# Two streams of an eight-layer network: from two passes in turn to alternating main parts on shared PSUM banks

**Profile.** How to read it: one execution, slowest core, us unless ns; L and a number is a source line. 1 busy time by engine, 2 the same in 40 slices (tenths; PEclk the granted TensorE clock), 3 DMA queues, 4 the chain that set the end, 5 groups by cost and what they waited for, 6 DMA issues and landing times. The chain is left out here.

```text
span 1337.8 us, 18539 instructions
## 1 busy us (share of the span) xinstructions
PE 898.2 (67%) x6840; PEld 593.9 (44%) x6840; DVE 844.8 (63%) x1864; ACT 501.1 (37%) x1064; POOL 161.6 (12%) x194
## 2 busy tenths in 40 slices
PE   3775886784677767364857767867748676864657
PEld 1234355563265344353633442745535442543545
DVE  6774536626644769978378635646365456798865
ACT  1642130152323248755335312121414131786442
POOL 0441001010420000000006300010213100000000
PEclk7795886986786787555778758968959778875558
DMA  6000000000000000000000000000000000000000
GB/s 212 1 1 0 1 1 0 2 2 1 0 1 1 1 1 0 1 0 1 1 6 0 1 1 0 1 1 1 2 1 0 1 0 1 0 1 1 1 0 6
DMA packets 3004, 8.59 MB, mean 6 GB/s; under 512 B 1593, under 2 KB 1593, under 8 KB 2721
## 3 DMA queue, kind: packets, MB, share of 16 engines
q1 hardware_dynamic: 2914, 7.41, 1.8%
HBM read 7.08 MB, written 0.34 MB: 6 GB/s over the span
## 5 line engine op out<-in xcount | busy, mean ns | idle before, releaser
L464 PE MATMUL banks<-p_embed,xn 82*64 82x82 f32 x112 | 21.1, 344 | 116.1 <-DVE xn L411 116.1
L2423 PE MATMUL banks<-attn_diag,attn_e 82*82 82x82 f32 x512 | 68.9, 316 | 39.4 <-DVE attn_z L2665 20.8
L2423 PEld LDWEIGHTS banks<-attn_diag,attn_e 82*82 82x82 f32 x512 | 63.7, 226 | 51.8 <-issue 29.5
L2437 PE MATMUL banks<-attn_frac,attn_vals 82*64 82x82 f32 x512 | 42.5, 349 | 59.0 <-DVE attn_frac L2700 59.0
L1655 ACT ACTIVATE ffn_probs<-banks 82x984 f32<-82x984 f32 x40 | 37.3, 982 | 103.9 <-PE banks L1544 103.9
L444 POOL TENSOR_TENSOR ffn_sums<-ffn_sums,neg_half 82x4 f32<-82x4 f32 x20 | 19.8, 1004 | 412.4 <-DVE ffn_sums L407 412.4
L464 PEld LDWEIGHTS banks<-p_embed,xn 82*64 82x64 f32 x112 | 12.8, 159 | 123.0 <-DVE xn L411 123.0
L544 POOL TENSOR_TENSOR mamba_drive<-mamba_spread_b,mamba_dtx 128x328 f32<-128x328 f32 x64 | 57.0, 898 | 70.0 <-DVE mamba_dtx L768 36.2
L2437 PEld LDWEIGHTS banks<-attn_frac,attn_vals 82*64 82x64 f32 x512 | 35.9, 224 | 66.5 <-DVE attn_frac L2700 33.3
L832 DVE TENSOR_TENSOR_SCAN mamba_state<-banks,mamba_drive 128x328 f32<-128x328 f32 x64 | 53.3, 832 | 14.5 <-issue 7.8
L1587 DVE TENSOR_REDUCE ffn_maxima<-banks 82x4 f32<-82x328 f32 x80 | 47.9, 660 | 15.5 <-PE banks L1555 15.5
(11 more groups left out here) (438 smaller groups left out, 2424.5 us busy)
## 6 DMA issues: line engine op xcount, KB each, us to landing
p_rest<-p_rest_dram SPq DMA_DIRECT2D x1, 2476.0 KB
low<-p_low_rest_dram SPq DMA_DIRECT2D x1, 1524.5 KB
patches<-p_patches_dram SPq DMA_DIRECT2D x3, 288.0 KB, 3.5
p_pairs<-p_pairs_dram SPq DMA_DIRECT2D x1, 514.0 KB
p_scan<-p_scan_dram SPq DMA_DIRECT2D x1, 419.5 KB
p_narrow_rest<-p_narrow_rest_dram SPq DMA_DIRECT2D x1, 381.0 KB
h<-p_text_dram SPq DMA_DIRECT2D x2, 164.0 KB
out_dram<-h SPq DMA_DIRECT2D x4, 82.0 KB
```

The lines of the kernel that those rows point to most:

```text
L464: last = pe.transpose(w.psum[bank][0:f, u * TP:(u + 1) * TP], src[:, u, :], w.ident[0:TP, 0:TP])
L2423: last = pe.matmul(ps[4 + par][0:TP, (2 * c + t) * TP:(2 * c + t + 1) * TP], e[:, i, par, c, t * TP:(t + 1) * TP], diag[:, j % 2, 2 * par ...
L2437: last = pe.matmul(ps[6 + tile % 2][par * D:(par + 1) * D, 0:TP], vals[:, 2 * (tile // 2) + t, hd * D:(hd + 1) * D], frac[:, j % STEPS, pa ...
```

**Old kernel.**

- time, median of 3 runs: 1338.7 us (1337.39 to 1339.54)
- profiled execution, span: 1337.8 us
- TensorE (PE) busy: 898.2 us, 67%
- VectorE (DVE) busy: 844.8 us, 63%
- ScalarE (ACT) busy: 501.1 us, 37%
- GpSimd (POOL) busy: 161.6 us, 12%
- TensorE weight loads (PEld): 593.9 us, 44%
- instructions: 18539

**Reference program.**

```python
h = concat([tok(x), txt], axis=1)              # [8, 164, 64]
h = h + mamba(layernorm(h))                    # scan, out projection, layernorm, 2-layer GELU net, layernorm
h = h + moe0(layernorm(h))                     # 8 experts, gate of the best one
h = h + attn1(layernorm(h))                    # 8 heads, kernel features, causal, output over its denominator
h = h + ffn1(layernorm(h))                     # 4x4 softmax heads, gate, layernorm, 2 small matmuls, layernorm, gate
h = h + attn2(layernorm(h))                    # linear attention, instance norm of k and v
h = h + ffn2(layernorm(h))                     # softmax attention + RMS norm + 8 SwiGLU experts, top 2
h = h + attn3(layernorm(h))                    # 8 heads, filtered scores, softmax, a * (sin * exp + cos), a @ v
h = h + ffn3(layernorm(h))                     # 8 GELU experts, top 2
```

**Patch.** Each pass becomes a stream with its own `h`, `xn`, `xT`, and one PSUM bank of its own (banks 6 and 7) for heads and tails. The mains of both streams share banks 0 to 5 and one region of memory. A main is entered only when TensorE, ScalarE and VectorE have left the main before it; the order is mamba of stream 0, mamba of stream 1, ffn0 of stream 0, and so on. ffn2 is cut in two layers, attention with its router as tail (2a) and the experts (2b).

Every engine program is now a generator that yields after a step. For each engine a fixed table of counts says how many steps of stream 0, then of stream 1, come next in its instruction stream. The all-engine barriers between layers are gone, semaphores are cleared by SyncE in the background, and the constants made from weights once (`fold`) move into the first ffn0. The filler matmuls (`keep_busy`) of attn1 are dropped, its output goes to two banks instead of four, and the first group of mamba's out projection and norm, which ran between steps of the scan, moves behind the scan. The diff, cut to its core:

```diff
+class Stream:
+    def __init__(self, nc, w, s):
+        self.s, self.side = s, w.psum[6 + s]
...
+        self.h = w.hs[s]
+        self.xT, self.xn = sb("xT", [128, GROUPS, COLS]), sb("xn", [TP, NT, D])
...
+class Layer:
...
+        self.main, self.side = w.memory.main(name), w.memory.side(name, st.s)
+        self.nth = 2 * self.k + st.s
...
+    def enter(self, eng):
+        if self.nth:
+            for left in self.w.left.values():
+                eng.wait_ge(left, self.nth)
+
+    def leave(self, eng, engine, last, value):
+        eng.wait_ge(last, value)
+        eng.sem_inc(self.w.left[engine], 1)
...
+def head_tensor(pe, w, st, xn_ready, turned, xT_ready):
+    for g in range(GROUPS):
+        pe.wait_ge(xn_ready, g + 1)
+        if g:
+            pe.wait_ge(xT_ready, g)
+        turn_tokens(pe, w, st.side, tiles(st.xn, g)).then_inc(turned, 1)
+        yield
...
-                if t == QG + 4:
-                    out_proj(0)
-            pe.wait_ge(b_ready, Q)
-            pe.wait_ge(scanned, Q)
-            turn_mix(0)
...
+        layer.leave(pe, "tensor", y_sum, Q)
+        for g in range(GROUPS):
+            pe.wait_ge(y_ready, GROUPS)
+            if g:
+                pe.wait_ge(mix_read, g)
+            for u in range(U):
+                o = S[0:TP, u * D:(u + 1) * D]
...
-                    if b:
-                        pe.wait_ge(o_read, 2 * (b - 1) + t + 1)
                     for hd in range(8):
-                        o = ps[4 + 2 * t + hd // 4][0:TP, (hd % 4) * (D + 1):(hd % 4 + 1) * (D + 1)]
...
+                if b or t:
+                    pe.wait_ge(o_read, 2 * b + t)
+                for hd in range(8):
+                    o = ps[4 + hd // 4][0:TP, (hd % 4) * (D + 1):(hd % 4 + 1) * (D + 1)]
...
+def lane(st, engine, eng):
+    for layer in st.layers:
+        programs = {"tensor": layer.tensor, "scalar": layer.scalar, "vector": layer.vector, "gpsimd": layer.gpsimd}
+        yield from programs[engine](eng)
+
+def take_turns(turns, lanes):
+    for i, count in enumerate(turns):
+        for _ in range(count):
+            next(lanes[i % PASSES])
+    for rest in lanes:
+        for _ in rest:
+            pass
+
+TURNS = {
+    "tensor": (
+        6, 2, 103, 2, 1, 2, 2, 1, 3, 2, 1, 1, 1, 34, 1, 2, 1, 63, 2, 2, 3, 1, 2, 1, 2, 1, 1, 1, 1, 1, 1, 1, 5,
...
+LAYERS = [mamba, ffn0, attn1, ffn1, attn2, ffn2a, ffn2b, attn3, ffn3]
...
-            for layer in LAYERS:
-                new = layer(nc, d, w)
...
+        @block.tensor
+        def _(pe):
+            take_turns(TURNS["tensor"], [lane(st, "tensor", pe) for st in w.streams])
```

More of the change, by code:

```diff
@@ L338, in begin @@
     return sems
[L341 to L393, removed]
@@ L401, in normalize @@
 def normalize(dve, steps, groups, eps, var_ready, rstd_ready, base, centre=True, ready=None, again=0.0):
-    squared_rows(dve, steps, [t[0:4] for t in groups], centre)
+    yield from squared_rows(dve, steps, [t[0:4] for t in groups], centre)
     f, back = groups[0][0].shape[2], len(groups) - 1
@@ new lines, in scalar @@
+    def scalar(act):
+        layer.begin(act)
+        yield from head_scalar(act, st, turned, xT_ready)
+        layer.enter(act)
+        if st.s == 0:
+            yield from fold_scalar(act, w, vo_done, vo_copied)
+        for g in range(GROUPS):
+            for c in range(2):
+                act.wait_ge(h_ps, 2 * g + c + 1)
+                w.tables.use(act, "gelu_and_others")
+                act.activation(hid[:, g, c, :], ps[2 * g + c][:, 0:COLS], ACT.Gelu).then_inc(hid_ready, 1)
+                yield
+        for g in range(GROUPS):
+            act.wait_ge(z_ready, g + 1)
+            w.tables.use(act, "exp_and_others", "natural_log_exp_and_others")
+            act.activation(tiles(ex, g), tiles(z, g), ACT.Exp).then_inc(ex_ready, 1)
+            yield
+        layer.leave(act, "scalar", ex_ready, GROUPS)
+        layer.end(act, "scalar")
+        yield
@@ new lines, in attn1, with gpsimd @@
+    s_ps, probs_ready, o_ps, o_read, summed = sem("s_ps", "probs_ready", "o_ps", "o_read", "summed")
+    ps = w.psum
+    def gpsimd(pool):
+        layer.begin(pool)
+        yield from head_gpsimd(pool, w, st, var_ready, rstd_ready)
+        if st.s == 0:
+            pool.wait_ge(rstd_ready, GROUPS)
+            layer.enter(pool)
+            pool.memset(vals[:, :, :, D:D + 1], 1.0).then_inc(ones_ready, 1)
+            layer.end(pool, "gpsimd", ones_ready, 1)
+        else:
+            layer.end(pool, "gpsimd", rstd_ready, GROUPS)
+        yield
@@ new lines, in ffn1 @@
+    layer = Layer(nc, w, st, "ffn1")
+    sb, own, sem = layer.main, layer.side, layer.sem
+    xn, xT, squares, S = st.xn, st.xT, st.squares, st.side
+    sxT = sb("sxT", [128, GROUPS, COLS])
+    sx = sb("sx", [TP, NT, D])
+    vals = sb("vals", [TP, NT, 4, 32])
+    den = sb("den", [TP, 2, 16])
+    nonzero, ov = own("nonzero", [TP, NT, D]), own("ov", [TP, NT, 256])
+    ovT = own("ovT", [128, 2, GROUPS, COLS])
+    gs = own("gs", [TP, NT, 16])
+    gstat = own("gstat", [TP, NT, 4])
+    mixed = own("mixed", [TP, NT, D])
@@ new lines, in heads_norm @@
+                v_step.did(dve.tensor_tensor(rows4(end, g), rows4(end, g), each(bias[:, :], R), ALU.add))
+                yield
+        yield from heads_norm(mixed, f_n, f_g, 1, w.f1_ln_g, w.f1_ln_b)
+        for g in range(GROUPS):
+            wait_back(v_step, dve, GROUPS - 1)
+            v_step.did(dve.tensor_scalar(tiles(f_nz, g), tiles(f_g, g), 0.0, None, ALU.not_equal))
+            yield
+        v_step.wait(dve)
+        dve.wait_ge(p_ps, 1)
+        for g in range(GROUPS):
+            dve.scalar_tensor_tensor(out=tiles(hx, g), in0=in_tokens(S, g), scalar=0.0, in1=tiles(f_nz, g),
+                                     op0=ALU.max, op1=ALU.mult).then_inc(t_in, 1)
+            yield
@@ new lines, in vector @@
+        dve.wait_ge(p_ps, 2)
+        for g in range(GROUPS):
+            v_step.did(dve.tensor_tensor(tiles(mixed, g), in_tokens(S, g), tiles(f_nz, g), ALU.mult))
+            yield
+        for g in range(GROUPS):
+            wait_back(v_step, dve, GROUPS - 1)
+            v_step.did(dve.tensor_tensor(tiles(mixed, g), tiles(mixed, g), tiles(f_g, g), ALU.add))
+            yield
+        v_step.wait(dve)
+        yield from heads_norm(mixed, mixed, f_g, 2, w.f1_fn_g, w.f1_fn_b)
+        dve.wait_ge(p_ps, 3)
@@ new lines, in attn3 @@
+    layer = Layer(nc, w, st, "attn3")
+    sb, sem = layer.main, layer.sem
+    xn, xT = st.xn, st.xT
+    qf, kf = sb("qf", [128, GROUPS, 4, COLS]), sb("kf", [128, GROUPS, 4, COLS])
+    vals = sb("vals", [TP, NT, 512])
+    step = [2, 2, SEQ]
+    mag, low = sb("mag", [TP, 2] + step), sb("low", [TP, 2] + step)
+    e, z, frac, damp = (sb(n, [TP, STEPS] + step) for n in ("e", "z", "frac", "damp"))
+    diag = sb("diag", [TP, 2, 4, TP])
+    peak, total = sb("peak", [TP, STEPS, 4]), sb("total", [TP, STEPS, 4])
@@ new lines, in attn3, with q_bank, flat, cosine @@
+    scores_ps = w.banks[0:TP, SCORES:SCORES + 2, 0:2 * SEQ].rearrange("p a (c n) -> p a c n", c=2)
+    def q_bank(i):
+        return SCALED if i < 4 and i % 2 == 0 else OTHER
+    def flat(t, j):
+        return t[:, j, :, :, :].rearrange("p a c n -> p (a c n)")
+    def cosine(j):
+        return qf[0:TP, 0, 2 * (j % 2):2 * (j % 2) + 2, :].rearrange("p c n -> p (c n)")
+    def gpsimd(pool):
+        layer.begin(pool)
+        yield from head_gpsimd(pool, w, st, var_ready, rstd_ready)
+        layer.end(pool, "gpsimd", rstd_ready, GROUPS)
+        yield
@@ new lines, in tensor @@
+        for j in range(STEPS + 3, ALL - 2):
+            scores(j)
+            yield
+        pe.wait_ge(v_ready, NT)
+        for i in range(STEPS):
+            if i < 2:
+                scores(ALL - 2 + i)
+                yield
+            weigh(i)
+            yield
+        for i in range(STEPS):
+            turn_scaled(STEPS + i)
+            yield
+            if i == 3:
+                turn_out(0, NT // 2, 0)
+                yield
+        for i in range(STEPS):
+            weigh(STEPS + i)
+            yield
@@ new lines, in take_turns, with set_up @@
+def take_turns(turns, lanes):
[7 more added lines that the diff above has]
+    "tensor": (
[5 rows of a table added]
+    "scalar": (
[4 rows of a table added]
+    "vector": (
[8 rows of a table added]
+    "gpsimd": (
+        3, 2, 34, 7, 3, 5, 3, 28, 3, 3, 6, 2, 19, 17, 11, 2, 4, 10, 3, 4, 4, 4, 3, 3, 3, 3,),
+}
+LAYERS = [mamba, ffn0, attn1, ffn1, attn2, ffn2a, ffn2b, attn3, ffn3]
+def set_up(nc, ctx, d, w):
+    allocate(nc, ctx, w)
+    w.stored, w.late = nc.alloc_semaphore("stored"), nc.alloc_semaphore("late")
+    w.tables = Tables()
+    loading_sems = begin(nc, ctx, d, w)
+    for layer in LAYERS:
+        for st in w.streams:
+            layer(nc, w, st)
+            if layer is mamba:
+                st.layers[0].sems += loading_sems[st.s::PASSES]
@@ L2793, with _ @@
-LAYERS = [ffn0, attn1, ffn1, attn2, ffn2, attn3, ffn3]
```

(19 more changed lines are left out.)

4206 lines of the change are left out of this document (2290 added, 1916 removed), and 16 rows, old and new, of the table TURNS.

**Estimate beforehand.** No engine is full; the normalization chains opening layers and the layers' serial tails bound the kernel. 226 us hidden, less 75 for VectorE and 20 for attn1, gives 131, about 1205 us; set at 1190, range 1115 to 1250 us.

**Effect.** The kernel now needs 10.9% more time.

The changed kernel takes 1485.99 us (median of 4 runs, 1483.88 to 1487.92), the kernel before in the same measurement 1339.12 us (1337.39 to 1341.96): a ratio of 1.1095, with a 95% interval of 1.1074 to 1.1116. It is 147 us slower, where 149 us less had been predicted.

A forecast was written before the change was run, and what follows sets the result against it.

The forecast's parts named there:

- the sentence that the other mains, on six banks, lose little: Main parts of all layers but attn1, on six shared PSUM banks: little loss claimed, no us charged for it.
- The term for what leaves the path: Heads and tails of the layers: 80 + 50 + 72 + 24 = 226 us hidden, less 75 us charged for VectorE.
- The term for attn1: attn1's output banks, four to two: VectorE waits 3.75 us in nearly each of 8 batches; some 20 us come back.
- The rival: Fixed two-stream order on each engine: late resting steps hold the main, 240 us back, about 1350 us; chance of slower 0.05.

**Why the prediction was wrong.**

**The cause.** The kernel became 147 us slower because the layers, rebuilt so that the two streams can share the PSUM banks, became about 302 us longer, while running the streams through each other gave back 156 us. Both numbers come from one run: the changed kernel, with each engine issuing whole layers of one stream and then the other, took 1642.35 us, against 1340.6 before and 1485.99 with interleaving. 1340 + 302 - 156 = 1486. Most of the 302 us is in the main parts (mains) of attn3 and of the softmax in ffn1 and ffn2; some 68 us are in the tails, the serial steps that close mamba and ffn1.

**The step that failed is the sentence that the other mains, on six banks, lose little.** It gave all mains but attn1's a price of nothing, without a row. Measured, each piece alone in the kernel before:

| piece of the rebuilt layers | us |
|---|---|
| attn3: the change's order of steps on TensorE, VectorE and ScalarE, the next scores behind the scaled products | 74.1 |
| attn3: one pair of score banks instead of two | 39.3 |
| ffn1, ffn2: two row strips at a time instead of four, and two pairs of score banks instead of three for the values | 97.7 |
| attn1: two output banks, no fillers | 25.5 |
| mamba: first group's tail behind the scan | 5.9 |
| rest of the 302, not run alone | 60 |

So attn3 and the softmax, the mains that the prediction left at their old price, cost about 210 us. The rest of 60 us, with the 5.9 us of mamba above it, fits the traces of the run without interleaving: there mamba's tail takes 45.8 and 46.7 us in the two streams instead of 25.4, and ffn1's 50.4 and 48.3 instead of 36.3, together 68 us more. That the tails' single side bank makes them so long is not shown.

**The banks themselves are the smaller part.** In attn3 the lost pair costs 39.3 us. In the softmax it costs about 11 us, an estimate: with four strips on two pairs of banks the kernel before took 31.5 us more, but some 20 of these arose in the half that finds the maxima, where the change keeps its three pairs. The other 160 us come from how the work was laid out anew.

In attn3, TensorE was given the next scores behind products that wait for a VectorE copy late in the step. VectorE, which before was nearly never idle in this loop and set its step of 5.4 us, then waits for a chain of copy, scaled products, scores and two ScalarE steps: 4.9 us in a step of 10.3 us, and 89.4 us over both streams. With two pairs of banks and that order the wait is the same 4.90 us. With only the two TensorE steps exchanged in the changed kernel, on its one pair, the step is 5.2 us again and the kernel takes 1418.2 us, 68 us less.

In the softmax, two row strips at a time instead of four (score matmuls side by side, on 32 rows of TensorE's array each) make the beat of the values (the time from one of VectorE's divisions to the next) 8.10 us instead of 3.54 us on the same two pairs of banks. The Trainium skill says, in "TensorEngine Tiling (Array Packing)" under "Gotcha 1: PSUM Pressure", that different row tiles write to different banks, which is how four strips come to need four banks in a call. Here four strips at once on four banks in all cost 31.5 us, and two strips at once 97.7 us.

**The term for what leaves the path was too large, and its number was met by luck.** The prediction let 226 us of heads (the normalizations that open the layers) and tails leave the path and took off 75 us, since VectorE must run them between the main's own steps: 151 us net. Interleaving gave 156 us. That the heads are hidden is shown directly: TensorE's wait for their transposes fell from 116.1 to 20.8 us. But the 156 us are counted from layers whose tails had first grown by 68 us. Against the kernel before, heads and tails shortened the path by only some 90 us (an estimate: 156 - 68 = 88; and 1340 + 236 - 1486 = 90, with 236 us for the pieces of attn3, softmax and attn1 measured alone).

**The term for attn1 was nearly right, and its mechanism held.** It put 20 us on the halved output banks, for a wait of 3.75 us in nearly each of 8 batches. That piece alone (two banks instead of four, fillers dropped) in the kernel before cost 25.5 us, and VectorE's waits for the second half grew from 11.7 us in 4 to 30.2 us in 8, each up to 3.8 us.

**The rival was not the main cause.** The prediction's slower side, 1350 us, was a fixed order on each engine in which a late step of the resting stream holds up the main. Without interleaving the kernel is 156 us slower, so the table of turns is no net loss. A loss by the order of the two streams does show in the trace: in both streams TensorE issues the first steps of ffn1's tail ahead of the next main, which so begins about 11 us after VectorE's last output of the main before (12 us in one, from 539.51 to 551.29). What such places cost in all was not measured. The order whose price was measured, 74.1 us, is the one inside attn3's own loop.

**What could have been read ahead.** The new place of the scores and the loop over two strips are in the parts of the change that the cut diff leaves out, and the trace of the kernel before held the price of the first. Its attn3 ran at VectorE's pace, 5.37 us from step to step, because the next scores ran 0.4 us after the start of a step, 3 us ahead of VectorE's copy. With the scores behind the products that wait for that copy, the durations of the same step add up to a chain: 4.4 us to the copy's end, then 1.2 for the scaled products, 0.8 for the scores, 0.7 and 0.84 for ScalarE's two steps, 8 us in all. The prediction summed what the change was about, and left the mains at the price of the old ones.

**To carry to other kernels.**

When a change takes buffers from a loop so that something else may run beside it, price the loop anew: list what each engine issues in one step, and see whether the producer of the next step still stands ahead of the first wait on this step's consumer. A spare buffer helps only if the matmul that fills it is not in line behind such a wait. And run the new parts once without the overlap that they were built for: one run tells the gain of the overlap (156 us) from the price of the parts (302 us), which the total hides. Read in that run, too, whether what the overlap hides has itself become longer (68 us here), before the gain is called a gain on the old kernel.

**What the runs showed of the hardware.**

TensorE's clock fell behind a short wait, and a busy TensorE did not bring it back. In the kernel before with two row strips at a time in the softmax, the granted clock was 1.00 (of 2.4 GHz) from 248 to 268 us, with TensorE busy for 19.86 us of 20. Between the maxima and the values TensorE then waited 1.34 us for VectorE's last maxima, and was busy for 0.66 us of 272 to 274; from 274 to 276 the clock was 0.59, and from 276 on 0.50, which is 1.2 GHz. From 274 to 346 us it averaged 0.50, with TensorE busy for 70.5 us of these 72. With four strips the same place looks the same at first: a wait of 2.50 us, then a clock of 0.50 from 928 to 934 us. But there the clock was 0.88 from 934 to 936 and 1.00 from 936 to 938, and the values ran at 0.98 with TensorE busy for 13.00 us of 13.00. In these 13 us it issued 304 matmuls, against 185 in 20 us at 0.50 with two strips. The Trainium skill says, in "TensorE: Matmul & The Clock Gate" under "What's actually happening", that the gate sets the rate by how busy the engine has recently been. The fall behind the wait agrees with that. The 72 us at 0.50 do not, if busy is what the profile counts, and the measurement decides; why the clock stayed down is not shown by any run.

If all of the beat of 8.10 us went with the clock, it would be 4.05 us at the upper level (an estimate, half of it), against 3.54 us with four strips; so the low clock may be most of what two strips cost. The shares of clock and strips were not told apart.

The clock also made the chain in attn3 longer: over 60 us of the changed kernel's loop (1030 to 1090 us) it was 0.56, and the scaled products and scores took 2.50 and 1.39 us; over 21 us of the loop with the scores put first (1024 to 1045 us) it was 0.92, and they took 1.37 and 0.80 us. So 1.7 us of the 4.9 us that VectorE lost in a step go with the clock, and the rest with the order (an estimate from these two steps).
